# The node table of a graph attention layer in four row groups of TensorE, and the stage between two layers in seven chunks over four engines

## What was changed

The input of the table is loaded in four parts, tile n into the 32 partitions of row group n mod 4, and W once for each row group; the table's matmuls go round the four groups, each group into a PSUM bank of its own, in two rounds of 14 and 11 tiles a group; each round has four copies and one store. `acc` is 128 partitions high for that, and the attention layer uses 35 of them as before. The stage between the layers is taken in seven chunks of 14 tiles: VectorE, GpSimd and ScalarE each do some steps of a chunk, with a semaphore for each step, and each chunk's stores are issued when it is made. The edge layer and the last stage are as they were.

```diff
         layer0 = ExitStack()
-        acc = layer0.enter_context(nc.sbuf_tensor("acc", [R0, ACC], F32))
+        acc = layer0.enter_context(nc.sbuf_tensor("acc", [P, ACC], F32))
...
+            def chunk(tile, c):
+                return tile[:, c * NG:(c + 1) * NG]
+            def part(c, n):
+                return parts3[:, c * NG:(c + 1) * NG, n * F:(n + 1) * F]
+            def per_node(row, c):
+                return stat[:, row, c * NG:(c + 1) * NG]
+            def spread(row, c):
+                return per_node(row, c).unsqueeze(2).to_broadcast([P, NG, F])
+            def sums(c):
+                return p_n[c % 2][:, 0:NG * R0].rearrange("p (n f) -> p n f", f=R0)
             block = st.enter_context(nc.Block())
             @block.sync
             def _(sp):
                 sp.dma_start(xn[:].rearrange("p n f -> p (n f)"), xN).then_inc(x_landed, 16)
-                sp.wait_ge(x1_made, 1)
-                sp.dma_start(table1.rearrange("(n p) f -> p n f", p=P), x1[:]).then_inc(x1_stored, 16)
-                sp.dma_start(rows_d, x1[:].rearrange("p n f -> p (n f)")).then_inc(x1_stored, 16)
-                sp.wait_ge(x1_made, 2)
-                sp.dma_start(parts_d[0:NN * P].rearrange("(n p) f -> p n f", p=P), parts3[:]).then_inc(x1_stored, 16)
+                sp.wait_ge(none_made, 1)
                 sp.dma_start(parts_d[NN * P:(NN + 1) * P], no_part[:]).then_inc(x1_stored, 16)
-                sp.wait_ge(x1_stored, 64)
+                for c in range(CH):
+                    sp.wait_ge(x1_made, c + 1)
+                    sp.dma_start(table1[c * NG * P:(c + 1) * NG * P].rearrange("(n p) f -> p n f", p=P), chunk(x1, c)).then_inc(x1_stored, 16)
+                    sp.dma_start(rows_d[:, c * NG * F:(c + 1) * NG * F], chunk(x1, c).rearrange("p n f -> p (n f)")).then_inc(x1_stored, 16)
+                    if c >= 1:
+                        sp.wait_ge(low_made, c)
+                        sp.dma_start(parts_d[(c - 1) * NG * P:c * NG * P].rearrange("(n p) f -> p n f", p=P), chunk(parts3, c - 1)
+                                     ).then_inc(x1_stored, 16)
+                sp.wait_ge(low_made, CH)
+                sp.dma_start(parts_d[(CH - 1) * NG * P:CH * NG * P].rearrange("(n p) f -> p n f", p=P), chunk(parts3, CH - 1)
+                             ).then_inc(x1_stored, 16)
+                sp.wait_ge(x1_stored, 16 * (3 * CH + 1))
             @block.tensor
             def _(pe):
-                for g in range(NN // NG):
-                    if g >= 2:
-                        pe.wait_ge(sums_copied, g - 1)
+                for c in range(CH):
+                    if c >= 2:
+                        pe.wait_ge(scaled, c - 1)
                     for j in range(NG):
-                        n = g * NG + j
-                        mm = pe.transpose(p_n[g % 2][:, j * R0:(j + 1) * R0], acc[:, n * P:(n + 1) * P], ident[0:R0, 0:R0])
+                        n = c * NG + j
+                        mm = pe.transpose(p_n[c % 2][:, j * R0:(j + 1) * R0], acc[0:R0, n * P:(n + 1) * P], ident[0:R0, 0:R0])
                     mm.then_inc(sums_mm, 1)
+            @block.gpsimd
+            def _(pool):
+                pool.wait_ge(x_landed, 16)
+                for s in range(CH + 3):
+                    if s < CH:
+                        pool.tensor_tensor(chunk(xn, s), chunk(xn, s), bias_b[:].unsqueeze(1).to_broadcast([P, NG, F]), ALU.add
+                                           ).then_inc(with_bias, 1)
+                        pool.wait_ge(with_bias, s + 1)
+                        pool.wait_ge(scaled, s + 1)
+                        pool.tensor_tensor(chunk(x1, s), chunk(x1, s), chunk(xn, s), ALU.add).then_inc(with_x, 1)
+                    if 0 <= s - 1 < CH:
+                        pool.wait_ge(mean_made, s)
+                        pool.tensor_tensor(chunk(x1, s - 1), chunk(x1, s - 1), spread(0, s - 1), ALU.subtract).then_inc(centred, 1)
+                    if 0 <= s - 3 < CH:
+                        pool.wait_ge(inverted, s - 2)
+                        pool.tensor_tensor(chunk(x1, s - 3), chunk(x1, s - 3), spread(3, s - 3), ALU.mult).then_inc(x1_made, 1)
             @block.scalar
             def _(act):
-                act.wait_ge(want_sqrt, 1)
-                act.activation(stat[:, 0], stat[:, 1], ACT.Sqrt).then_inc(got_sqrt, 1)
+                for s in range(CH + 6):
+                    if 0 <= s - 1 < CH:
+                        act.wait_ge(centred, s)
+                        act.activation(chunk(sq, s - 1), chunk(x1, s - 1), ACT.Square).then_inc(squared, 1)
+                    if 0 <= s - 2 < CH:
+                        act.wait_ge(var_made, s - 1)
+                        act.activation(per_node(2, s - 2), per_node(1, s - 2), ACT.Sqrt).then_inc(rooted, 1)
+                    if 0 <= s - 3 < CH:
+                        act.wait_ge(x1_made, s - 2)
+                        act.activation(part(s - 3, 0), chunk(x1, s - 3), ACT.Copy).then_inc(top_made, 1)
+                    if 0 <= s - 4 < CH:
+                        act.wait_ge(less_top, s - 3)
+                        act.activation(part(s - 4, 1), chunk(sq, s - 4), ACT.Copy).then_inc(mid_made, 1)
+                    if 0 <= s - 5 < CH:
+                        act.wait_ge(less_mid, s - 4)
+                        act.activation(part(s - 5, 2), chunk(sq, s - 5), ACT.Copy).then_inc(low_made, 1)
             @block.vector
             def _(dve):
@@ -143,28 +190,30 @@
                     ins.then_inc(d4, 1)
                     dve.wait_ge(d4, done[0])
-                for g in range(NN // NG):
-                    dve.wait_ge(sums_mm, g + 1)
-                    dve.tensor_copy(sums[:, g * NG:(g + 1) * NG].rearrange("p n f -> p (n f)"), p_n[g % 2][:, 0:NG * R0]
-                                    ).then_inc(sums_copied, 1)
-                dve.wait_ge(sums_copied, NN // NG)
-                then(dve.tensor_scalar(stat[:, 2], sums[:, :, ONE], 1.0 / BIG, None, ALU.max))
-                then(dve.reciprocal(stat[:, 3], stat[:, 2]))
-                then(dve.tensor_tensor(x1[:], sums[:, :, 0:F], stat[:, 3].unsqueeze(2).to_broadcast([P, NN, F]), ALU.mult))
-                then(dve.tensor_tensor(x1[:], x1[:], bias_b[:].unsqueeze(1).to_broadcast([P, NN, F]), ALU.add))
-                dve.wait_ge(x_landed, 16)
-                then(dve.tensor_tensor(x1[:], x1[:], xn[:], ALU.add))
-                layernorm(then, dve, got_sqrt, want_sqrt, x1[:], stat, sq[:])
-                dve.sem_inc(x1_made, 1)
-                then(dve.memset(no_part[:], 0.0))
-                then(dve.tensor_copy(parts3[:, :, 0:F], x1[:]))
-                then(dve.tensor_tensor(sq[:], x1[:], parts3[:, :, 0:F], ALU.subtract))
-                then(dve.tensor_copy(parts3[:, :, F:2 * F], sq[:]))
-                then(dve.tensor_tensor(sq[:], sq[:], parts3[:, :, F:2 * F], ALU.subtract))
-                then(dve.tensor_copy(parts3[:, :, 2 * F:3 * F], sq[:]))
-                dve.sem_inc(x1_made, 1)
+                dve.memset(no_part[:], 0.0).then_inc(none_made, 1)
+                for s in range(CH + 6):
+                    if s < CH:
+                        dve.wait_ge(sums_mm, s + 1)
+                        then(dve.tensor_scalar(per_node(4, s), sums(s)[:, :, ONE], 1.0 / BIG, None, ALU.max))
+                        then(dve.reciprocal(per_node(5, s), per_node(4, s)))
+                        dve.tensor_tensor(chunk(x1, s), sums(s)[:, :, 0:F], spread(5, s), ALU.mult).then_inc(scaled, 1)
+                    if 0 <= s - 1 < CH:
+                        dve.wait_ge(with_x, s)
+                        then(dve.tensor_reduce(per_node(0, s - 1), chunk(x1, s - 1), AX_X, ALU.add))
+                        dve.tensor_scalar(per_node(0, s - 1), per_node(0, s - 1), 1.0 / F, None, ALU.mult).then_inc(mean_made, 1)
+                    if 0 <= s - 2 < CH:
+                        dve.wait_ge(squared, s - 1)
+                        then(dve.tensor_reduce(per_node(1, s - 2), chunk(sq, s - 2), AX_X, ALU.add))
+                        dve.tensor_scalar(per_node(1, s - 2), per_node(1, s - 2), 1.0 / F, EPS, ALU.mult, ALU.add).then_inc(var_made, 1)
+                    if 0 <= s - 3 < CH:
+                        dve.wait_ge(rooted, s - 2)
+                        dve.reciprocal(per_node(3, s - 3), per_node(2, s - 3)).then_inc(inverted, 1)
+                    if 0 <= s - 4 < CH:
+                        dve.wait_ge(top_made, s - 3)
+                        dve.tensor_tensor(chunk(sq, s - 4), chunk(x1, s - 4), part(s - 4, 0), ALU.subtract).then_inc(less_top, 1)
+                    if 0 <= s - 5 < CH:
+                        dve.wait_ge(mid_made, s - 4)
+                        dve.tensor_tensor(chunk(sq, s - 5), chunk(sq, s - 5), part(s - 5, 1), ALU.subtract).then_inc(less_mid, 1)
...
-        xT_s = acc[0:F, 0:NN * P]
-        w_s = sb("w_s", [F, F + 2])
+        acc = acc_all[0:R0]
+        LANES, DEEP = P // F, 14
```

(62 more changed lines are left out.)

## The program it belongs to

```python
def _layernorm(x, eps=1e-05):
    return (x - mean(x)) / sqrt(var(x) + eps)

def _L0_gnn_ref(x, edge_index, W, att_src, att_dst, bias):      # attention layer
    h = x @ W
    a_src, a_dst = h @ att_src, h @ att_dst
    e = leaky_relu(a_src[src] + a_dst[dst], 0.2)
    ex = exp(e - segment_max(e, dst)[dst])
    alpha = ex / segment_sum(ex, dst)[dst]
    return segment_sum(alpha[:, None] * h[src], dst) + bias

def _L1_gnn_ref(x, src, dst, vec, emb, norm, ...):              # edge layer
    # two small networks of emb give each edge its weights; they mix
    # x[src] and x[dst] twice, and edge_out is tanh of scalars, gated vectors
    return segment_sum(edge_out * norm[:, None], dst)

x = _layernorm(x + _L0_gnn_ref(x, edge_index, W, att_src, att_dst, bias))
x = _layernorm(x + _L1_gnn_ref(x, src, dst, edge_attr_3, edge_attr_10, edge_weight, ...))
```

## Baseline

| | us |
|---|---|
| median of three runs | 5872.0 |
| the profiled execution, its own time | 5875.15 |
| its span in the profile | 5873.3 |
| VectorE busy | 4730.2 (81%) |
| TensorE busy | 4137.1 (70%) |
| GpSimd busy | 4058.8 (69%) |
| ScalarE busy | 2487.0 (42%) |
| first gather of the attention layer | 68.09 |
| transposes of the stage between the layers seen from | 2317.76 |
| first load of the edge layer issued | 2388.46 |

### Its profile

The page is one execution under the profiler, slowest core; times in us unless marked ns, Lnnn a source line. Parts: engine busy times, 40 slices in busy tenths (PEclk is TensorE's granted clock), DMA queues, the critical chain, the costliest instruction groups (busy, mean ns, idle before and its releaser), DMA issues. The chain is left out here.

```text
span 5873.3 us, 131057 instructions
## 1 busy us (share of the span) xinstructions
PE 4137.1 (70%) x29696; PEld 3302.1 (56%) x29696; DVE 4730.2 (81%) x10763; ACT 2487.0 (42%) x7419; POOL 4058.8 (69%) x4187
## 2 busy tenths in 40 slices
PE   3233344433433333499999999999999999999997
PEld 2122222222222223378777777777778777777776
DVE  3355566655555556699999999999999999999998
ACT  0000011100000000266666666666666666666665
POOL 4777777777777760467777777777777777777774
PEclk9966666665666666699999999999999999999998
DMA  4222222222222220788888888888888888888884
GB/s 100 47 59 59 65 63 65 58 59 59 59 59 59 57 54 12 174 173 176 173 176 173 174 174 175 173 174 176 174 174 176 174 173 176 174 175 174 174 175 95
DMA packets 630073, 739.44 MB, mean 126 GB/s; under 512 B 383736, under 2 KB 527736, under 8 KB 627800
## 3 DMA queue, kind: packets, MB, share of 16 engines
q0 software_dynamic: 166400, 384.48, 37.1%
q1 hardware_dynamic: 463240, 351.18, 21.4%
HBM read 313.88 MB, written 94.20 MB: 69 GB/s over the span
## 5 line engine op out<-in xcount | busy, mean ns | idle before, releaser
L1012 POOL DMA_INDIRECT source<-table,idx_b x1664 | 1722.1, 1035 | 705.3 <-issue 486.2
L494 POOL DMA_INDIRECT rows<-table,idx_c x1664 | 1609.6, 967 | 573.8 <-issue 506.8
L1121 PE MATMUL p_sumb<-prodb,ident 128*128 128x192 f32 x6656 | 1235.1, 328 | 1.1 <-DVE prodb L1324 1.1
L1106 PE MATMUL p_w<-prod,ident 128*128 128x192 f32 x6656 | 1208.1, 330 | 23.0 <-DMA prod<-prod 20.5
L564 PE MATMUL win<-hot,rows 128*35 128x128 f32 x3328 | 650.6, 375 | 754.6 <-DVE hot L800 731.2
L1106 PEld LDWEIGHTS p_w<-prod,ident 128*128 128x128 f32 x6656 | 1095.7, 190 | 124.1 <-DMA prod<-prod 58.6
L1121 PEld LDWEIGHTS p_sumb<-prodb,ident 128*128 128x128 f32 x6656 | 1099.7, 190 | 65.8 <-DVE prodb L1324 1.7
L564 PEld LDWEIGHTS win<-hot,rows 128*35 128x35 f32 x3328 | 501.0, 159 | 975.3 <-issue 611.2
L1084 PE MATMUL p_w<-w_part,hid 96*128 96x512 bf16 (+1 forms) x3328 | 915.1, 356 | 178.8 <-DVE prod L1345 89.3
L812 DVE TENSOR_TENSOR acc<-acc,win 35x128 f32 x1664 | 464.6, 279 | 468.3 <-issue 255.4
L1339 DVE TENSOR_TENSOR prod<-p_w,v 128x768 f32<-128x768 f32 x832 | 789.3, 949 | 6.9 <-PE p_w L1106 6.9
(11 more groups left out here) (175 smaller groups left out, 4044.3 us busy)
## 6 DMA issues: line engine op xcount, KB each, us to landing
prod<-prod POOLq DMA_DIRECT2D x416, 768.0 KB
dst_row<-local_d SPq DMA_DIRECT2D x208, 512.0 KB
hid<-hid_d SPq DMA_DIRECT2D x208, 384.0 KB
hid_d<-high SPq DMA_DIRECT2D x312, 128.0 KB
nodes<-parts_d SPq DMA_DIRECT2D x1664, 24.0 KB
rows<-table,idx_c POOLq DMA_INDIRECT x1664, 2.5
hid_d<-middle SPq DMA_DIRECT2D x208, 128.0 KB
source<-table,idx_b POOLq DMA_INDIRECT x1664
```

What stands on the lines that cost most here:

```text
L494: pool.indirect_dma_start(rows[:, s, t], None, table, bass.IndirectOffsetOnAxis(ap=idx_c[:, s, t:t + 1], axis=0)).then_inc(rows_landed[s][ ...
L1012: pool.indirect_dma_start(source[:, b, t], None, table1, bass.IndirectOffsetOnAxis(ap=idx_b[:, b, t:t + 1], axis=0)).then_inc(source_lande ...
L1106: mm = pe.matmul(p_suma[:, h * HT * OA:(h + 1) * HT * OA], ident[:], prod[:, h, u], start=(u == 0), stop=(u == 7))
L1121: mm = pe.matmul(p_sumb[:, h * HT * OB:(h + 1) * HT * OB], ident[:], prodb[:, h, :, u, 0:OB], start=(u == 0), stop=(u == 7))
```

## Timing with the edit

New time over old: 0.9944, so faster.

The new kernel takes 5840.35 us (median of four runs, 5836.45 to 5841.46) where the kernel before took 5872.41: a ratio of 0.9944, with an interval of 0.9933 to 0.9956. That is 32 us less. The forecast was 5829, 43 us less. The profiled execution of the new kernel was the fastest of its four (5836.45 us, span 5834.6), and that of before was slower than its median (5875.15), so the two traces are 38.7 us apart where the medians are 32 apart; the traces show where the time went, the medians how much it is.

The account below looks back on a forecast made before the run. The prediction took the node table before the first gather and the stage between the layers to stand alone on the path: 5872 - 20 - 23 = 5829 us, range 5815 to 5848.

Parts of the forecast that it names:

- Four row groups overlap, the table takes TensorE 11 to 14 us in place of 42: Node table matmuls: four row groups overlap as the fc1 column groups do, taking 11 to 14 us instead of 42.
- The input lands up to 4 us later: Node table start: the input, now four loads of 512-byte pieces, may land 0 to 4 us later.
- The stores cost 5 to 8 us more, and the first gather is near 48 us: Node table end: a 42-tile last store with little TensorE time to hide behind costs 5 to 8 us; start gains 20.
- What the start gains, the whole attention layer gains: First layer: gathers follow one another without a stop, so the 20 us gained before the first gather carries through.
- The stage takes 47 us in place of 70.7: Stage between the layers, first transposes to edge layer's first load: seven chunks make it about 47 us, 23 us gained.
- only the last chunk's store is left, 3 to 5 us: End of the stage between the layers: stores run behind the chunks, leaving only the last chunk's, 3 to 5 us.
- GpSimd has 29 us of work in the stage: Stage between the layers: four GpSimd operations in each of seven chunks, at 1.13 and 0.94 us, sum to 29 us.
- The edge layer keeps its pace: Edge layer: unchanged pace assumed; a 0.7% slower pace over some 3400 us, with non-overlapping row groups, would give about 5880 us.

## Review

### Why the prediction was right in direction and range, and 11 us too hopeful

The measured time is 5840.35 us (5872.41 before); the forecast was 5829, with 5815 to 5848 as the range. **The main cause of the measured gain is the stage between the layers in chunks over four engines: its change alone took the kernel from 5873.16 to 5852.42 us, 20.7 less, of which its trace shows 14.2 in the stage itself. The new table alone gave 13.4 us (5859.76), and in that kernel all of it came after the first gather, which went out no earlier than before. Together that is 34 where the whole change gave 32. The main cause of the shortfall is that both stretches then ran into their stores, above all the table's: the first gather gained 5.7 us and not 20.** Point by point:

- *Four row groups overlap, the table takes TensorE 11 to 14 us in place of 42.* Right. 56 tiles went through in 6.3 us, so all 98 would take 11; with the wait for the copies between the rounds and the last copies it was 15 us from the first matmul to the last copy. The Trainium skill, "TensorE: Matmul & The Clock Gate", section Measured speedup vs the span model, says that matmuls of 32 rows in different row groups run concurrently and gives a measured speedup of 3.07 for four of them with 512 columns. Here, where loading the 128-column weights is most of the work, 112 passes took 6.3 us where they took 24 (0.214 us each): 3.8.
- *The input lands up to 4 us later.* Right: TensorE began at 19.2 us, not 18.36.
- *The stores cost 5 to 8 us more, and the first gather is near 48 us.* This is the step that failed. The first gather came at 62.35 us, 28 us behind the last copy. The old kernel's stores of 245 KB took 6.3 us each and were hidden because TensorE made 14 tiles in 6 us; put together, the table's 12,544 rows of 140 bytes need 33 us, at 50 GB/s. With rows padded to 192 bytes and nothing else changed, the stores landed in 9.6 and 8.7 us, the first gather went out at 44.2 us and the kernel took 5827.4 us; with the stores cut into seven it took 5839.2 us, and the first gather went out at 66 us. Both are single runs. The forecast had no row for what the stores need without a pause: the DMA engines' share of 0.31 before hides it, since at a spaced pace each packet took 16 ns and in one stream 58. The Trainium skill, "DMA: Bandwidth & Descriptors", section Specifications, says that transfers below 512 bytes make the DMA do a read-modify-write. If that alone set the pace, all short rows would be slow; of the traces those of 140-byte rows agree, those of 128 and 192 bytes do not.
- *What the start gains, the whole attention layer gains.* It rests on the forecast's saying that nothing of the attention layer starts before its first gather, and that does not hold: VectorE is ready 27 us sooner (last copy done at 34.2 us, not 61.1). It now does its work on the edge directions while GpSimd still waits for the table. Before, five gathers took 1.6 to 2.4 us beside it where others take 0.94, and a sixth 6.1; in the new kernel only one is held up, for 5.2 us, and the first 128 gathers take 164.8 us in place of 170.8. With the padded rows, where the gathers start early, they collide again and take 171.5. So 6 of the 12.4 us that the attention layer became shorter are shown to come from this. The other 6 are not settled: the kernel with the old table and the new stage ran this stretch 5.3 us faster than before without any change to it.
- *The stage takes 47 us in place of 70.7.* This failed too, by 10 us. It took 57.4 in place of 72.3 (the forecast began to count at 2317.76 us, where the first transpose went out at 2316.17). Two terms were mis-sized, the forecast's own terms adding up to 40 to 45 us and not 47. The load of the stage's input, 7.2 us, was not in the sum: before, VectorE needed the input only after its other steps, and now GpSimd begins with it. Loaded early, it made the stage 52.0 us and the kernel 5833.1. And *only the last chunk's store is left, 3 to 5 us* was 12.8 us: from the third chunk on a chunk's stores of 784 KB need 4.0 us, and the engines run ahead of them. With 224 KB more a chunk that became 4.6 us and the stage 59.8.
- *GpSimd has 29 us of work in the stage.* About right: its four operations took 9.2, 7.9, 7.5 and 7.3 us, 32 together, since some lasted 1.3 to 1.6 us beside VectorE's. The Trainium skill, "SBUF — State Buffer", section Who interferes with whom, says that a VectorE instruction with two SBUF inputs contends with a GpSimd instruction that reads SBUF. The trace agrees, here and for the gathers above.
- *The edge layer keeps its pace.* It did, within 0.3%: 3484.8 us before, 3476.8 to 3482.3 in the seven other traces. All seven lie below the one trace of before, the kernel with the new table alone (3481.7) too; whether that is more than the spread of executions is open.

The gain was forecast 11 us too high. Of the traces, the start fell short by 14 us (5.7 for 20) and the stage by 8 (14.9 for 23), while the attention layer gave 12 and the edge layer and last stage 6 that were not counted; the two traces lie 7 us further apart than the medians.

### What to carry to other kernels

When an engine's work ahead of a chain of stores is cut, ask what the stores need when nothing is between them: the landing time of each against the spacing that hid it tells it, and the busy share does not. Try padding the short rows of a DRAM table that is stored in one stream: here 192 bytes in place of 140, 37% more bytes, landed in under half the time. And when a stage is cut into chunks over several engines, the inputs that were needed late are needed at its start: load them in the stage before.

### What the runs showed of the hardware

- Sustained stores of 140-byte rows run at 50 GB/s, 58 ns a packet over the 16 engines (72 in the kernel with the new table alone), with 192-byte rows 23 ns; a burst of 1,792 of the 140-byte ones shows 16 ns a packet and still takes 6.3 us to land. Whether it is the start, the end or the shared borders of the rows in DRAM, or where they lie in SBUF, was not tried.
- A gather issued by GpSimd is held up by VectorE's operations with two fp32 inputs in SBUF, until they end. In the fence below one of 5.36 us ends at 77.07 us, and the gather begun at 72.64 ends 0.8 us later, after 5.24 us; the two gathers of the padded kernel that took 2.27 and 2.12 us also end 0.8 us after VectorE's operation. In this timeline of the new kernel the reciprocal of 10.55 us ahead of it, with one input, holds up none of the gathers beside it:

```profile
61.12 10.55 DVE L911 RECIPROCAL norm<-norm 128x1664 f32<-128x1664 f32 x1 [1.71 <-ACT norm L656]
70.14 0.94 POOL L550 DMA_INDIRECT rows<-table,idx_c  x1 [0.30 <-issue]
71.39 0.94 POOL L550 DMA_INDIRECT rows<-table,idx_c  x1 [0.30 <-issue]
71.71 5.36 DVE L912 TENSOR_TENSOR vec<-vec,norm 128x4992 f32<-128x4992 f32 x1
72.64 5.24 POOL L550 DMA_INDIRECT rows<-table,idx_c  x1 [0.30 <-issue]
```
